# Routing weights of a mixture of experts: spread over the partitions by DMA instead of a matmul

**Profile.** How to read it: one execution, slowest core, us unless ns; L and a number is a source line. 1 busy time by engine, 2 the same in 40 slices (tenths; PEclk the granted TensorE clock), 3 DMA queues, 4 the chain that set the end, 5 groups by cost and what they waited for, 6 DMA issues and landing times.

```text
span 413.6 us, 9988 instructions
## 1 busy us (share of the span) xinstructions
PE 355.7 (86%) x3665; PEld 289.6 (70%) x3665; DVE 302.2 (73%) x621; ACT 216.3 (52%) x448; POOL 239.7 (58%) x265
## 2 busy tenths in 40 slices
PE   0499687999999999999999967577779999999991
PEld 0345576899989999998999957445456776776760
DVE  3869767567666767666766568789998898888861
ACT  3444556453543546353544375363537687686771
POOL 0499826363535355462535476634448797897891
PEclk9999898999999999999999968868989999999997
DMA  3991000000000000000000000000000000000000
GB/s 91 362 266 28 7 8 8 8 8 4 11 5 10 6 6 6 6 0 0 0 0 0 2 0 2 0 2 0 0 1 1 2 1 25 0 16 9 0 25 25
DMA packets 11835, 9.86 MB, mean 24 GB/s; under 512 B 1401, under 2 KB 10402, under 8 KB 11810
## 3 DMA queue, kind: packets, MB, share of 16 engines
q1 hardware_dynamic: 11810, 9.53, 8.1%
HBM read 8.48 MB, written 1.05 MB: 23 GB/s over the span
## 4 chain that ended last, share of the span: by engine, by line
PE 44%; DVE 24%; POOL 14%; issue 8%; ACT 6%; DMA 1%; SPq 1%; DVEq 0%; POOLq 0%; ACTq 0%
PE psum L1001 6%; PE psum L1002 5%; PE psum L1003 5%; POOL att_a L431 5%; POOL att_a L407 4%; PE psum L1152 4%; PE psum L1174 4%; PE psum L1244 3%; DVE att_a L948 3%; PE psum L1245 3%; PE psum L1246 3%; PE psum L1266 2%; ACT att_a L546 2%; DVE cst L865 2%; PE psum L1032 2%
## 5 line engine op out<-in xcount | busy, mean ns | idle before, releaser
L458 POOL TENSOR_TENSOR parts<-att_b,parts 128x512 fp32r<-128x512 f32 x72 | 92.0, 1291 | 38.1 <-ACT parts L620 30.1
L599 ACT ACTIVATE att_a<-psum 128x512 f32<-128x512 f32 x72 | 42.9, 599 | 35.1 <-PE psum L1003 34.3
L1001 PE MATMUL psum<-parts 128*128 (+2 forms) x160 | 52.4, 328 | 4.2 <-ACT att_d L527 3.1
L961 DVE SCALAR_TENSOR_TENSOR att_b<-psum,att_a 128x512 f32<-128x512 f32 x72 | 49.4, 691 | 4.0 <-ACT att_a L599 0.9
L948 DVE TENSOR_TENSOR att_a<-psum,att_a 128x512 f32<-128x512 f32 x64 | 44.0, 688 | 11.0 <-ACT att_a L599 7.1
L620 ACT ACTIVATE parts<-att_b 128x512 fp32r<-128x512 f32 x72 | 44.9, 625 | 11.1 <-DVE att_b L961 11.1
L1002 PE MATMUL psum<-parts 128*128 (+2 forms) x160 | 49.8, 311 | 0.0
L1003 PE MATMUL psum<-parts 128*128 (+2 forms) x160 | 49.7, 310 | 0.0
L431 POOL TENSOR_TENSOR att_a<-att_a,cst 128x1024 f32<-128x1024 f32 x16 | 30.5, 1904 | 32.0 <-DVE cst L911 32.0
L400 POOL TENSOR_TENSOR lnst<-lnst,eps 128x1 f32<-128x1 f32 x16 | 3.0, 189 | 72.2 <-DVE lnst L886 72.2
L1244 PE MATMUL psum<-parts 128*128 128x512 f32 x72 | 40.1, 556 | 1.5 <-POOL parts L458 0.8
(11 more groups left out here) (203 smaller groups left out, 843.3 us busy)
## 6 DMA issues: line engine op xcount, KB each, us to landing
x_sb<-x SPq DMA_DIRECT2D x4, 256.0 KB, 6.3
ctx<-ctx SPq DMA_DIRECT2D x16, 64.0 KB, 1.8
out<-att_d SPq DMA_DIRECT2D x4, 256.0 KB, 2.3
cst<-consts SPq DMA_DIRECT2D x1, 560.0 KB, 6.6
att_a<-L_xattn_Wq SPq DMA_DIRECT2D x1, 512.0 KB
att_a<-L_xattn_Wkv SPq DMA_DIRECT2D x1, 512.0 KB
att_c<-L_xattn_Wkv SPq DMA_DIRECT2D x1, 512.0 KB, 6.6
bv_b<-L_xattn_bkv SPq DMA_DIRECT2D x1, 512.0 KB, 8.0
```

The source lines that it names most:

```text
L458: tt(in_lo[c % 3], inner_sl[c % IN_SLOTS], f32(in_hi[c % IN_SLOTS]), ALU.subtract).then_inc(pool_inlo, 1)
L599: activation(relu_sl[c % 3], bank(H_BANKS[c % 3]), ACT.Relu).then_inc(act_relu, 1)
L961: stt(inner_sl[c % IN_SLOTS], bank(H_BANKS[c % 3]), 0.0, once, ALU.max, ALU.mult).then_inc(dve_inner, 1)
L1001: mm(out, w[0], v[0], start=True, stop=False)
```

**Starting point.**

- time, median of 3 (lowest, highest): 415.12 us (414.25, 415.21)
- the profiled execution: its time, its span: 415.41 us, 413.6 us
- busy share of the span, PE / VectorE / GpSimd / ScalarE: 86% / 73% / 58% / 52%
- granted clock of TensorE, mean: 0.952
- HBM read, written: 8.48 MB, 1.05 MB

**Reference program.**

```python
topk_idx, topk_w = _router(x, gate_w, e_bias)          # 6 of 32 experts for each token
combine = zeros((T, N_EXPERTS)).at[arange(T)[:, None], topk_idx].add(topk_w)
h = relu(einsum('th,eih->tei', x, up_w)) ** 2          # 64 hidden values for each expert
h = h * combine[:, :, None]
moe_out = einsum('tei,ehi->th', h, down_w)
shared = (relu(x @ shared_up_w.T) ** 2) @ shared_down_w.T
return moe_out + shared
```

**Modification.** The splitting and the spreading matmul go. The weights are transposed as float32, copied to SBUF by ScalarE, stored to HBM by DMA, and loaded again by DMA with each expert's row on 64 partitions, for two units at a time into one of four slots in SBUF. The three PSUM banks that come free are given to up. The first two steps of the last tiles' routing move ahead of unit 0 and the others shift; ScalarE issues the stores of the output instead of SyncE.

```diff
-N_ROUTER = 36
+N_ROUTER = 31
+AHEAD = 4
-        comb_t = att_d[0:3 * E, 0:NT * P // 2].bitcast(BF16)
+        comb_t = u_sb[0:E, :, :].rearrange("p j d -> p (j d)")
+        comb_d = nc.dram_tensor("comb_d", [NG, E, TG], F32, kind="Internal").ap()
+        shares_sl = [att_c[:, i * 2 * TG:(i + 1) * 2 * TG].rearrange("p (c t) -> p c t", c=2) for i in range(2)]
+        shares_sl += [v_sl[i][:, :, :].rearrange("p (c h) d -> p c (h d)", c=2) for i in range(2)]
-        H_BANKS, SHARE_BANKS, DOWN, FIN = (0, 1, 6), (2, 3, 7), 4, 5
+        H_BANKS, DOWN, FIN = (0, 1, 6, 2, 7, 3), 4, 5
 # SyncE
-            with sp.Fori(0, NG) as g:
-                sp.wait_ge(act_fin, g * TPG + TPG)
-                sp.dma_start(out_tiles[bass.ds(g, 1)].rearrange("g p j d -> (g p) j d"), fin).then_inc(out_stored, 16)
+            def comb_stored(g):
+                sp.wait_ge(act_ct, g + 1)
+                sp.dma_start(comb_d[g], comb_t[:, g * TG:(g + 1) * TG]).then_inc(comb_out, 16)
+            comb_stored(0)
+            for g in range(NG):
+                sp.wait_ge(comb_out, (g + 1) * 16)
+                for j in range(NRC // 2):
+                    if j == AHEAD + 1 and g + 1 < NG:
+                        comb_stored(g + 1)
+                    if g * NRC // 2 + j >= AHEAD:
+                        sp.wait_ge(dve_prod, g * NRC + 2 * (j + 1 - AHEAD))
+                    for a in range(2):
+                        pair = comb_d[g].rearrange("(c a) t -> a c t", a=2)[a][2 * j:2 * j + 2, :]
+                        sp.dma_start(shares_sl[j % AHEAD][a * NS:(a + 1) * NS], pair.partition_broadcast(NS)).then_inc(in_shares[j % AHEAD], 16)
 # ScalarE
+            def store(g):
+                act.wait_ge(act_fin, g * TPG + TPG)
+                nc.scalar.dma_start(out_tiles[...], fin).then_inc(out_stored, 16)
 # VectorE
-            def router_parts(tiles):
-                parts3 = c3[:, tiles[0]:tiles[-1] + 1, :, :]
-                then(nc.vector.tensor_copy(parts3[:, :, 0, :], val(5, tiles)))
-                then(tt(val(6, tiles), val(5, tiles), parts3[:, :, 0, :], ALU.subtract))
-                then(nc.vector.tensor_copy(parts3[:, :, 1, :], val(6, tiles)))
-                then(tt(val(6, tiles), val(6, tiles), parts3[:, :, 1, :], ALU.subtract))
-                then(nc.vector.tensor_copy(parts3[:, :, 2, :], val(6, tiles)))
             def weighted(g, c):
                 dve.wait_ge(act_relu, g * NC + (c + 1))
-                dve.wait_ge(pe_bc, g * NRC + (c + 1))
+                if c % 2 == 0:
+                    dve.wait_ge(in_shares[c // 2 % AHEAD], g * (NRC // 2 // AHEAD * 32) + (c // 2 // AHEAD + 1) * 32)
                 if some(g * NC + (c + 1 - 3)):
                     dve.wait_ge(dve_inner, g * NC + (c + 1 - 3))
-                tt(prod_sl[c % 3], bank(SHARE_BANKS[c % 3]), relu_sl[c % 3], ALU.mult).then_inc(dve_prod, 1)
+                tt(prod_sl[c % 3], shares_sl[c // 2 % AHEAD][:, c % 2, :], relu_sl[c % 3], ALU.mult).then_inc(dve_prod, 1)
 # VectorE, group 0: the routing of the last tiles
-                    if c == 2:
-                        router_sums(LATE_TILES, 2)
-                    elif c == 4:
-                        router_groups(LATE_TILES)
+                    if c == 3:
+                        router_cut(LATE_TILES)
                     elif c == 6:
-                        router_cut(LATE_TILES)
-                    elif c == 8:
                         router_experts(LATE_TILES)
-                    elif c == 10:
+                    elif c == 9:
                         router_shares(LATE_TILES)
-                    elif c == 12:
-                        router_parts(LATE_TILES)
+            router_sums(LATE_TILES, 2)
+            router_groups(LATE_TILES)
             ffn_steps(dve, unit, tail)
 # TensorE
-                    last = tr(bank(FIN)[0:3 * E, i * P // 2:(i + 1) * P // 2].bitcast(BF16), c3[:, g * TPG + i, :, :].rearrange("p k e -> p (k e)"), ident16[:, :])
+                    last = tr(bank(FIN)[0:E, i * P:(i + 1) * P], comb[:, g * TPG + i, :], ident)
             def up(g, c):
-                if some(g * NC + (c - 2)):
-                    pe.wait_ge(dve_inner, g * NC + (c - 2))
+                if some(g * NC + (c - 5)):
+                    pe.wait_ge(dve_inner, g * NC + (c - 5))
             def unit(g, c):
-                    mm(bank(SHARE_BANKS[c % 3]), spread[:, c, :, :].rearrange("p a i -> p (a i)"), comb_t[:, toks], start=True, stop=True).then_inc(pe_bc, 1)
```

More of the change, by code:

```diff
@@ L183, in decoder @@
         gate_nat, gate_t, eb_b = sb("gate_nat", [E, D]), sb("gate_t", [P, E]), sb("eb_b", [P, E])
-        spread = u_sb[0:3 * E, 0:NT // 2, :].rearrange("p j d -> p (j d)").bitcast(BF16).rearrange("p (c a i) -> p c a i", c=NRC, a=2)
         r_1_sb = sb("r_1", [P, 4, len(EARLY_TILES)])
-        ident16 = sb("ident16", [P, P], BF16)
+        comb_d = nc.dram_tensor("comb_d", [NG, E, TG], F32, kind="Internal").ap()
         fst, fmv, frs, fnm = sb("fst", [P, TPG, 6]), sb("fmv", [P, TPG, 2]), sb("frs", [P, TPG]), sb("fnm", [P, TPG])
@@ L194, in decoder @@
         r_g = [r_room[:, 3 * n_e + i * n_g:3 * n_e + (i + 1) * n_g] for i in range(9)]
-        n_1, n_c = len(EARLY_TILES), NT * 3 * E // 2
-        c3 = bv_b[:, 0:n_c].bitcast(BF16).rearrange("p (t k e) -> p t k e", t=NT, k=3)
+        n_1, n_c = len(EARLY_TILES), NT * E
+        comb = bv_b[:, 0:n_c].rearrange("p (t e) -> p t e", t=NT)
         r_g.append(bv_b[:, n_c:n_c + n_g])
@@ L206, in decoder @@
         in_x, in_ctx = sems("in_x0 in_x1 in_x2 in_x3"), sems("in_ctx0 in_ctx1 in_ctx2 in_ctx3")
+        comb_out, in_shares = sems("comb_out")[0], sems("in_shares0 in_shares1 in_shares2 in_shares3")
         pool_init, dve_k, act_k, pe_k, pool_xb, pool_c, act_xn, dve_stat1, pool_r1, pe_dft = sems("pool_init dve_k act_k pe_k pool_xb pool_c act_xn dve_stat1 pool_r1 pe_dft")
@@ L213, in decoder @@
         pe_wo, dve_res, dve_mv, pool_ve, pool_rs, dve_x2, pe_wffn, act_whi, pool_wlo, pe_gate = sems("pe_wo dve_res dve_mv pool_ve pool_rs dve_x2 pe_wffn act_whi pool_wlo pe_gate")
-        pool_biased, pool_marks, act_spread, act_gate, pe_lg, act_sig, dve_r, pe_ct, act_ct, pe_h, pe_bc, act_relu, dve_prod = sems("pool_biased pool_marks act_spread act_gate pe_lg act_sig dve_r pe_ct act_ct pe_h pe_bc act_relu dve_prod")
+        pool_biased, pool_marks, act_gate, pe_lg, act_sig, dve_r, pe_ct, act_ct, pe_h, act_relu, dve_prod = sems("pool_biased pool_marks act_gate pe_lg act_sig dve_r pe_ct act_ct pe_h act_relu dve_prod")
         dve_inner, act_inhi, pool_inlo, pe_down, dve_y, pe_fin, dve_fmv, pool_fv, pool_frs, act_fin = sems("dve_inner act_inhi pool_inlo pe_down dve_y pe_fin dve_fmv pool_fv pool_frs act_fin")
@@ L334, in _ @@
             nc.gpsimd.memset(minus[:, :], -1.0).then_inc(pool_init, 1)
+            nc.gpsimd.memset(fnm[:, :], 0.0).then_inc(out_stored, 16)
             pool.wait_ge(pool_init, 4)
@@ L578, in step @@
                     x1_rounded(s + 1)
-                if isinstance(q, int) and q * ATT_SLOTS == NT and s == 0:
-                    for e in range(2):
-                        activation(spread[:, :, e, :], over(con("expand", 3 * E).rearrange("p (c a) -> p c a", a=2)[:, :, e], [3 * E, NRC, EI], 2), ACT.Copy).then_inc(act_spread, 1)
             att_steps(act, step)
@@ L590, in shares @@
                 act.wait_ge(pe_ct, g + 1)
-                activation(comb_t[:, g * TG:(g + 1) * TG], bank(FIN)[0:3 * E, 0:TG // 2].bitcast(BF16), ACT.Copy).then_inc(act_ct, 1)
+                activation(comb_t[:, g * TG:(g + 1) * TG], bank(FIN)[0:E, :], ACT.Copy).then_inc(act_ct, 1)
             shares(0)
@@ L598, in unit @@
                 act.wait_ge(pe_h, g * NC + (c + 1))
-                activation(relu_sl[c % 3], bank(H_BANKS[c % 3]), ACT.Relu).then_inc(act_relu, 1)
+                activation(relu_sl[c % 3], bank(H_BANKS[c % 6]), ACT.Relu).then_inc(act_relu, 1)
                 if isinstance(g, int) and g == 0 and c - 1 in SHARE_UNITS:
@@ L605, in unit @@
                     inner_round(g - 1, NC + c - 2)
-                if LAG + 9 <= c < LAG + 9 + TPG and not (isinstance(g, int) and g == 0):
-                    final_norm(g - 1, [c - LAG - 9])
+                if LAG + 8 <= c < LAG + 8 + TPG and not (isinstance(g, int) and g == 0):
+                    final_norm(g - 1, [c - LAG - 8])
+                if c == LAG + 8 + TPG and not (isinstance(g, int) and g == 0):
+                    store(g - 1)
             def final_norm(g, tiles):
@@ L614, in final_norm @@
                     activation(fin[:, j, :], bank(FIN)[:, j * P:(j + 1) * P], ACT.Identity, scale=frs[:, j:j + 1], bias=fnm[:, j:j + 1]).then_inc(act_fin, 1)
+            def store(g):
+                act.wait_ge(act_fin, g * TPG + TPG)
+                nc.scalar.dma_start(out_tiles[g if isinstance(g, int) else bass.ds(g, 1)].rearrange("p j d -> p j d" if isinstance(g, int) else "g p j d -> (g p) j d"), fin).then_inc(out_stored, 16)
             def inner_round(g, c):
```

(28 more changed lines are left out.)

**Forecast.** TensorE was taken to pace groups 1 to 3 at 1.61 us a unit. Exclusion adds 17.8 us over 48 units, final-norm operations 1.5 us in each of three groups: 415.1 + 22, 437 us, 80% range 424 to 448.

**After the run.** Slower: a run takes 1.7% more time than it did.

The changed kernel takes 421.6 us, median of four (420.84 to 424.55), against 415.16 us before (414.25 to 415.49): a ratio of 1.0172, 95% interval 1.012 to 1.0224. It is slower, by 6.4 us; the forecast was 437 us. Beside the first four experiments the kernel before took 414.9 us, the median of its six fast runs; a seventh was slow, 576.81 us, and is left out.

The account below looks back on a forecast made before the run.

Parts of the forecast that it names:

- the two operations exclude each other: In each unit, the weighting with both operands in SBUF and GpSimd's subtraction cannot run together: 1.29 + 0.69 us.
- What it costs in a unit: A unit with routing in groups 1 to 3 needs 1.98 us instead of 1.61, 0.37 us more.
- Over how many units: The extra 0.37 us falls on 48 units of groups 1 to 3, 17.8 us.
- GpSimd's small operations for the final norm: They come onto GpSimd's path, estimated 1.5 us in each of three groups.
- group 0's gain of about 6 us would be eaten: Group 0 gains about 6 us of splitting, lost to collisions, units behind the router and the HBM round trip.
- the broadcast keeps up: The load of weights from HBM, 0.5 MB per two units, keeps up with four slots ahead.
- The other side: No exclusion at full width: VectorE paces at about 1.45 us per unit, three groups gain some 6 us, 404 us; faster 0.10.

Follow-up runs that it names:

- the first four experiments: Changed kernel with weighting from PSUM 407.81 us, almost no broadcasts 423.68, up two units ahead 424.84; kernel before with weighting from SBUF 425.93 us.
- the exclusion alone: Kernel before, with the weighting reading a 128x512 SBUF tile left from attention instead of the PSUM bank of spread weights: 425.93 us, ratio 1.0283.

**Why the direction was right and the size wrong.**

The main cause of the measured 6.4 us: the weighting now has both operands in SBUF, and such an operation of VectorE and GpSimd's subtraction wait for each other: where both have work, they take turns of 0.55 and 1.15 us. With only one operand of the weighting read from PSUM again in the changed kernel, the time fell from 421.6 to 407.8 us; with only one operand moved to SBUF in the kernel before, the time rose from 414.9 to 425.9 us. The rest of the change is worth about 7.1 us on the good side (414.9 to 407.8) against 13.8 us that the two operands in SBUF cost there, so the sum is a loss.

- **That the two operations exclude each other** was read from one 128x128 routing operation that took 1.28 us beside GpSimd and 0.29 us without it, and held for the full width: the subtraction went from 1.29 to 1.50 us in the mean and the weighting from 0.69 to 0.85 and 0.98 us. The Trainium skill states this ("SBUF — State Buffer", section "Who interferes with whom"): a VectorE instruction with two SBUF inputs contends with a GpSimd instruction that reads SBUF, one with at most one SBUF input, outside the 2-port modes, does not. Both halves show here, the second in the operation that reads PSUM and stayed at 0.69 us.
- **What it costs in a unit** is the step that failed. The prediction charged the weighting's whole recorded time, 1.29 + 0.69 = 1.98 us a unit. The trace shows 1.70 us: where both have work, the weighting takes a turn of 0.55 us, not 0.69, and the subtraction one of 1.15 us, not 1.29. A record is longer than the stretch that shuts the other engine out: with the weighting cut from 512 to 256 columns that stretch halved, from 0.55 to 0.28 us, but the free record only went from 0.69 to about 0.42 us. Against the 1.61 us at which TensorE started its down products before, that is 0.09 us a unit, not 0.37.
- **Over how many units** was the second miss. The prediction took 1.61 us for all units of the loop. In the kernel before, VectorE alone set part of each group: it took 1.95 us a unit where the statistics of the final norm fall between, and 1.32 us where it caught up. Where a unit takes 1.95 us, 1.70 us fits inside. So the three groups lost 10.8 us, where 22.3 us were forecast.
- **The rest of those 10.8 us is not steady pace.** Five units of a group at 0.1 us are 0.5 us. Counted from VectorE's addition that closes the group before, unit 9 adds 1.0 us in every group: its weighting stands about 1.8 us behind a backlog of GpSimd, and with the exclusion alone in the kernel before it stood 1.7 us. Behind GpSimd's small operations for the final norm, priced at 1.5 us a group, about 0.7 us is added. In groups 2 and 3 unit 7 already comes 1.4 us later than before. Two windows of the changed kernel, at the addition that opens group 2, show why; columns: window, length, busy us (instructions) of PE, PEld, DVE, ACT, POOL, granted clock, DMA share, GB/s:

```profile
345.70:348.60 2.90, 0.31 (x2) 0.03 (x1) 2.87 (x5) 2.01 (x4) 2.56 (x2) 0.99 0.57 162
348.60:352.00 3.40, 3.40 (x11) 2.71 (x11) 2.43 (x4) 0.00 (x1) 1.63 (x2) 0.51 0.57 133
```

  TensorE, ahead of everyone, is idle for 2.6 us until VectorE closes the group, and then runs at a granted clock of 0.51, the lower level of 1.2 GHz. At the start of group 1 TensorE idled even longer (2.98 us), but there the clock stayed at 1.00 and unit 7 was not late. The clock is a follow-up cost, estimated at 1 us in each of groups 2 and 3: group 2 took 33.6 us and group 1 32.6 us, and with up kept two units ahead the third group ran at 1.00 and took 28.1 instead of 29.1 us. It is not the main cause: with the exclusion alone, the kernel before lost 3.4, 3.4 and 2.7 us in its groups with its clock at 1.00.
- **That group 0's gain of about 6 us would be eaten** was wrong: 5.0 us were gained up to its end, and 7.0 us with the weighting read from PSUM. The traces account for it by the splitting that is gone (3.3 us of VectorE for the early tiles, 3.1 us for the late ones) and by the first routing steps, which ran beside GpSimd at 1.1 to 1.3 us for three of them and now take at most 0.19 us each ahead of unit 0; VectorE waits 2.8 us for the first broadcast to land, where it waited 2.0 us for TensorE. Of these parts none was tried alone. That up runs five units ahead is worth 3.2 us here (424.8 us with the wait for the second unit before), also ahead of the loop.
- **That the broadcast keeps up** held. With 56 of 64 broadcasts left out, the groups changed by 0.1 us at most. The Trainium skill ("SBUF — State Buffer", section "Who interferes with whom") states that DMA never contends with a compute engine; the first two groups of the loop agree, at 134 to 140 GB/s.
- **The other side**, 404 us if nothing excluded the two, was near the 407.8 us of the weighting read from PSUM, but not for its reason, and that is luck: it gave the loop 6 us for one matmul of seven less, and the loop gained next to nothing (84.3 against 84.5 us). The five units that run while a group is being closed did go from 1.61 to 1.4 us each, near the 1.45 us that it took for all units. But GpSimd runs nine subtractions there in 11.63 us with hardly a gap, VectorE still takes 1.9 us for a unit with statistics, and TensorE waits. In the second group, where the mean granted clock fell to 0.94, 30.1 us against 29.4 before took back most of what the first had gained (28.6 us).

**What to carry to other kernels.**

When an operand moves from PSUM to SBUF, look at what GpSimd does at that moment: an operation of VectorE with two SBUF operands beside a busy GpSimd has a price on both engines, and the small operations that already run there show it ahead of time. Charge the columns moved and not the whole record, and charge it in the units where nothing slower sets the pace; where GpSimd has a backlog, one such operation can wait for more than a whole subtraction (here 1.79 us). Here the cure was to take relu a second time from PSUM inside the weighting, which gave 407.8 us instead of 421.6 us.

**What the hardware showed.**

From the end of GpSimd's subtraction to the end of the waiting weighting 0.55 us passed with 512 columns and 0.28 us with 256, 1.0 to 1.1 ns for a column, while the free operations are recorded with 0.69 and about 0.42 us: the exclusion is shorter than the record. Where the two took turns without a pause, neither engine shows an idle gap for it; the wait lies inside the records. And 64 broadcasts of 256 KB, 16.8 MB read from HBM and spread over 64 partitions each, ran beside all engines without a measurable price in the three groups of the loop.
